# Selective-scan stage: output product and a third of the input product on GpSimd, skip term as a diagonal matmul

### What is the reference?

```python
A_bar = jnp.exp(dt_e * A)                                # dt_e = dt[..., None]
Bu = dt_e * B_coef[:, :, None, :] * xc[..., None]

def step(hst, inp):
    Ab, bu, c = inp
    hst = Ab * hst + bu
    return (hst, jnp.einsum('bds,bs->bd', hst, c))
h0 = jnp.zeros((B, D_INNER, D_STATE), x.dtype)           # D_INNER = 384, D_STATE = 16
_, ys = jax.lax.scan(step, h0, ...)
y = jnp.swapaxes(ys, 0, 1)
y = y + xc * D_skip
y = y * jax.nn.silu(z)
x = residual + y @ w_out
```

### What was edited?

The whole output product moves to GpSimd, and so does one of the three chunks of the input product; GpSimd reads both B and C from copies that ScalarE makes of the spread PSUM banks (now two banks a copy, in four buffers). VectorE makes its two chunks of the input product two steps ahead. The skip term is no longer three VectorE operations but three matmuls with a diagonal matrix diag(D), which open the accumulation of a group. The scan waits for the output product as before. The buffers `pick` and `skip` lie in a part of the weights' memory that is free in this stage.

```diff
@@ -99,7 +99,7 @@
         self.filled = nc.alloc_semaphore("tables_zeroed")
 
     FILL = 2304
-    SCRATCH = 10496
+    SCRATCH = 10944
 
     def zeroing(self, rows, words):
 
@@ -1875,12 +1875,13 @@
 
 
 
-    C, OWN = DI // 128, 1
+    C, OWN, SPREADS = DI // 128, 2, 4
     s = carve(m.scratch[:], {f"{k}{j}": (128, (C, N), F32) for j in range(2) for k in ("a", "b", "h", "y")}
-              | {f"c{j}": (128, (1, N), F32) for j in range(2)}
-              | {"pick": (96, (32,), BF16), "dtx": (128, (C, N), F32),
-                 "gated": (128, (C, N), F32)})
-    names = ("act_turn", "pick", "zero", "spread", "a", "b", "scan", "c", "y", "pool_y", "sum", "dtx", "skip", "gated", "out", "added")
+              | {f"bc{j}": (128, (2, N), F32) for j in range(SPREADS)}
+              | {"dtx": (128, (C, N), F32), "gated": (128, (C, N), F32)})
+    s |= carve(m.spare, {"pick": (96, (32,), BF16), "skip": (128, (C, 128), F32)})
+    names = ("act_turn", "pick", "zero", "skip", "spread", "a", "b", "pool_b", "scan", "bc", "y", "sum", "dtx",
+             "gated", "out", "added")
     sems = signals(nc, "mscan", *names)
     S = dict(zip(names, sems))
     bl = lambda t: t.rearrange("p (b l) -> p b l", l=L)
@@ -1894,6 +1895,7 @@
         def _(pe):
             pe.wait_ge(m.loaded, m.due)
             pe.wait_ge(S["pick"], 1)
+            pe.wait_ge(S["skip"], C)
 
             def out(g, c):
 
@@ -1908,8 +1910,7 @@
             def group(i, first):
                 def spread(q):
 
-                    pe.wait_ge(S["y"], STATES * i + q + 1)
-                    pe.wait_ge(S["pool_y"], STATES * i + q + 1)
+                    pe.wait_ge(S["bc"], STATES * i + q + 1)
                     for k in range(2):
                         last = nc.tensor.matmul(m.psum[:, 2 * (q % 2) + k, 0:N],
                                                 s["pick"][:, 16 * k + q:16 * k + q + 1].broadcast_to([96, 128]),
@@ -1917,25 +1918,26 @@
                     last.then_inc(S["spread"], 1)
 
                 def add(q):
-                    pe.wait_ge(S["y"], STATES * i + q + 3)
-                    pe.wait_ge(S["pool_y"], STATES * i + q + 3)
-                    if q == 0 and not first:
-                        pe.wait_ge(S["skip"], C * i)
+                    if q == 0:
+                        if not first:
+                            pe.wait_ge(S["gated"], i)
+                        for c in range(C):
+                            nc.tensor.matmul(m.psum[:, 4 + c, 0:N], s["skip"][:, c, :], xc[:, c, span(i, N)],
+                                             start=True, stop=False)
+                    pe.wait_ge(S["y"], STATES * i + q + SPREADS + 1)
                     for c in range(C):
                         last = nc.tensor.matmul(m.psum[:, 4 + c, 0:N], m.identity[:], s[f"y{q % 2}"][:, c, :],
-                                                start=q == 0, stop=q == STATES - 1)
+                                                start=False, stop=q == STATES - 1)
                     last.then_inc(S["sum"], 1)
 
                 spread(0)
                 spread(1)
-                if not first:
-                    out(i - 1, 0)
                 for q in range(STATES):
                     if q + 2 < STATES:
                         spread(q + 2)
                     add(q)
-                    if q == 0 and not first:
-                        out(i - 1, 1)
+                    if q < 2 and not first:
+                        out(i - 1, q)
 
             group(0, True)
             with pe.Fori(1, GROUPS) as i:
@@ -1946,53 +1948,68 @@
         @block.scalar
         def _(act):
             act.sem_inc(S["a"], 2)
+            act.sem_inc(S["bc"], 2)
             act.wait_ge(S["zero"], 2)
             with act.Fori(0, GROUPS) as i:
+                def copy(q):
+                    act.wait_ge(S["b"], STATES * i + q + 3)
+                    act.wait_ge(S["y"], STATES * i + q + 1)
+                    nc.scalar.activation(s[f"bc{q % SPREADS}"], m.psum[:, 2 * (q % 2):2 * (q % 2) + 2, 0:N],
+                                         ACT.Copy).then_inc(S["bc"], 1)
+
                 for q in range(STATES):
                     act.wait_ge(S["scan"], STATES * i + q + 1)
                     own_wait(act, S["act_turn"])
                     for c in range(C):
+                        if c == OWN:
+                            copy(q)
                         last = nc.scalar.activation(bl(s[f"a{q % 2}"][:, c, :])[:, :, 1:L],
                                                     bl(dt[:, c, span(i, N)])[:, :, 1:L],
                                                     ACT.Exp, scale=rates[:, c, q:q + 1])
                     last.then_inc(S["a"], 1)
-                    act.wait_ge(S["spread"], STATES * i + q + 1)
-                    act.wait_ge(S["pool_y"], STATES * i + q + 1)
-                    nc.scalar.activation(s[f"c{q % 2}"][:, 0, :], m.psum[:, 2 * (q % 2) + 1, 0:N],
-                                         ACT.Copy).then_inc(S["c"], 1)
 
         @block.gpsimd
         def _(pool):
-            pool.sem_inc(S["pool_y"], 2)
+            pool.sem_inc(S["y"], SPREADS)
+            pool.sem_inc(S["pool_b"], 2)
             with pool.Fori(0, GROUPS) as i:
+                def inputs(q):
+                    if q == 0:
+                        pool.wait_ge(S["dtx"], i + 1)
+                    pool.wait_ge(S["bc"], STATES * i + q + 3)
+                    pool.wait_ge(S["scan"], STATES * i + q + 1)
+                    nc.gpsimd.tensor_tensor(s[f"b{q % 2}"][:, OWN:C, :], s["dtx"][:, OWN:C, :],
+                                            s[f"bc{q % SPREADS}"][:, 0:1, :], ALU.mult).then_inc(S["pool_b"], 1)
+
+                inputs(0)
+                inputs(1)
                 for q in range(STATES):
-                    pool.wait_ge(S["c"], STATES * i + q + 1)
                     pool.wait_ge(S["scan"], STATES * i + q + 3)
                     pool.wait_ge(S["sum"], STATES * i + q + 1)
-                    nc.gpsimd.tensor_tensor(s[f"y{q % 2}"][:, OWN:C, :], s[f"h{q % 2}"][:, OWN:C, :],
-                                            s[f"c{q % 2}"].broadcast_to([128, C - OWN, N]),
-                                            ALU.mult).then_inc(S["pool_y"], 1)
+                    nc.gpsimd.tensor_tensor(s[f"y{q % 2}"], s[f"h{q % 2}"],
+                                            s[f"bc{q % SPREADS}"][:, 1:2, :].broadcast_to([128, C, N]),
+                                            ALU.mult).then_inc(S["y"], 1)
+                    if q + 2 < STATES:
+                        inputs(q + 2)
 
         @block.vector
         def _(dve):
-            for k, v in (("y", 2), ("scan", 2), ("sum", 2), ("added", 2), ("out", 2)):
+            for k, v in (("b", 2), ("scan", 2), ("sum", 2), ("added", 2), ("out", 2)):
                 dve.sem_inc(S[k], v)
             dve.wait_ge(m.loaded, m.due)
             nc.vector.tensor_copy(s["pick"], w["pick"]).then_inc(S["pick"], 1)
+            for c in range(C):
+                nc.vector.tensor_scalar(s["skip"][:, c, :], m.identity[:], w["D"][:, c:c + 1], None, ALU.mult
+                                        ).then_inc(S["skip"], 1)
             for j in range(2):
 
                 nc.vector.memset(s[f"a{j}"].rearrange("p c (b l) -> p c b l", l=L)[:, :, :, 0:1], 0.0
                                  ).then_inc(S["zero"], 1)
 
-            def skip_and_gate(g):
+            def gated(g):
                 dve.wait_ge(S["sum"], STATES * g + STATES + 2)
                 dve.wait_ge(S["out"], 2 * g + 2)
-                for c in range(C):
-                    nc.vector.scalar_tensor_tensor(out=s["gated"][:, c, :], in0=xc[:, c, span(g, N)],
-                                                   scalar=w["D"][:, c:c + 1], in1=m.psum[:, 4 + c, 0:N],
-                                                   op0=ALU.mult, op1=ALU.add).then_inc(S["skip"], 1)
-                dve.wait_ge(S["skip"], C * g + C)
-                nc.vector.tensor_tensor(s["gated"], s["gated"], gate[:, :, span(g, N)],
+                nc.vector.tensor_tensor(s["gated"], m.psum[:, 4:4 + C, 0:N], gate[:, :, span(g, N)],
                                         ALU.mult).then_inc(S["gated"], 1)
 
             def add(g, c):
@@ -2001,44 +2018,40 @@
                 nc.vector.tensor_tensor(d, m.psum[0:P, 7, 0:N], d, ALU.add).then_inc(S["added"], 1)
 
             def group(i, first):
-
+                if not first:
+                    dve.wait_ge(S["pool_b"], STATES * i + 2)
                 nc.vector.tensor_tensor(s["dtx"], dt[:, :, span(i, N)], xc[:, :, span(i, N)],
                                         ALU.mult).then_inc(S["dtx"], 1)
                 dve.wait_ge(S["dtx"], i + 1)
 
-                def spread_of(q, k, n):
-                    return m.psum[:, 2 * (q % 2) + k:2 * (q % 2) + k + 1, 0:N].broadcast_to([128, n, N])
-
                 def inputs(q):
                     dve.wait_ge(S["spread"], STATES * i + q + 1)
```

(31 more changed lines are left out.)

### Where does the old version spend its time?

The page is one execution under the profiler, slowest core; times in us unless marked ns, Lnnn a source line. Parts: engine busy times, 40 slices in busy tenths (PEclk is TensorE's granted clock), DMA queues, the critical chain, the costliest instruction groups (busy, mean ns, idle before and its releaser), DMA issues. The chain is left out here.

```text
span 3635.9 us, 43669 instructions
## 1 busy us (share of the span) xinstructions
PE 2617.7 (72%) x11238; PEld 1834.8 (50%) x11238; DVE 1699.3 (47%) x3302; ACT 994.1 (27%) x2186; POOL 651.7 (18%) x731
## 2 busy tenths in 40 slices
PE   7874888898899799697655555439999321779964
PEld 4642665653455466345333333329999111468832
DVE  2455443313899622207599999421111376111143
ACT  1242111134333322315644444212222110112201
POOL 0001000100000010000033333331110457012273
PEclk9776665697899899898799999659999655889986
DMA  4033000111000120000000000025554100035366
GB/s 169 39 123 108 0 0 0 46 45 68 0 0 0 33 72 6 17 0 8 4 1 0 0 0 0 13 68 157 146 151 122 45 23 9 0 99 146 108 65 61
DMA packets 81208, 177.49 MB, mean 49 GB/s; under 512 B 31507, under 2 KB 48610, under 8 KB 80802
## 3 DMA queue, kind: packets, MB, share of 16 engines
q1 hardware_dynamic: 60832, 147.86, 13.3%
q0 software_dynamic: 14720, 21.63, 4.7%
q10 hardware_dynamic: 5600, 7.38, 0.6%
HBM read 125.04 MB, written 51.77 MB: 49 GB/s over the span
## 5 line engine op out<-in xcount | busy, mean ns | idle before, releaser
L2583 PE MATMUL psum<-scratch,full 96*128 96x192 f32 (+1 forms) x2048 | 369.4, 346 | 39.3 <-ACT scratch L2614 39.3
L2583 PEld LDWEIGHTS psum<-scratch,full 96*128 96x128 f32 (+1 forms) x2048 | 362.0, 200 | 44.1 <-issue 43.7
L2650 DVE TENSOR_TENSOR scratch<-scratch,psum 128x192 f32<-128x192 f32 (+1 forms) x256 | 90.6, 354 | 540.5 <-ACT scratch L2624 540.5
L1972 POOL TENSOR_TENSOR scratch<-scratch 128x576 f32<-128x576 f32 x128 | 180.2, 1408 | 661.1 <-DVE scratch L2024 646.0
L2024 DVE TENSOR_TENSOR_SCAN scratch<-scratch 128x864 f32<-128x864 f32 x128 | 262.3, 2049 | 0.7
L1183 PE MATMUL psum<-scratch,weights 128*96 128x288 f32 x768 | 239.9, 437 | 20.3 <-DVE scratch L1249 20.3
L1925 PE MATMUL psum<-scratch,identity 128*128 128x288 f32 x768 | 216.4, 419 | 24.3 <-POOL scratch L1972 24.3
L1955 ACT ACTIVATE scratch<-full,rates 128x280 f32 x384 | 174.8, 518 | 124.2 <-DVE scratch L2024 121.6
L452 PE MATMUL psum<-full,weights 96*116 x384 | 137.7, 523 | 86.1 <-DVEq L480 44.6
L2554 POOL DMA_INDIRECT scratch<-rows,scratch x100 | 91.1, 911 | 589.6 <-DMA scratch<-tokens 551.8
L1925 PEld LDWEIGHTS psum<-scratch,identity 128*128 128x128 f32 x768 | 142.2, 197 | 64.5 <-issue 16.2
(11 more groups left out here) (395 smaller groups left out, 4605.4 us busy)
## 6 DMA issues: line engine op xcount, KB each, us to landing
full<-a_w SPq DMA_DIRECT2D x84, 576.0 KB, 5.8
y<-zeros SPq DMA_DIRECT2D x30, 1152.0 KB, 6.9
full<-f_W SPq DMA_DIRECT2D x16, 576.0 KB, 4.0
full<-f_Wgate SPq DMA_DIRECT2D x22, 348.0 KB, 3.5
full<-f_Wup SPq DMA_DIRECT2D x22, 348.0 KB, 4.2
full<-f_Wdown SPq DMA_DIRECT2D x22, 348.0 KB
y<-scratch ACTq DMA_DIRECT2D x50, 144.0 KB, 4.3
scratch<-patches SPq DMA_DIRECT2D x8, 864.0 KB, 4.5
```

Source lines behind the costliest of these rows:

```text
L1972: nc.gpsimd.tensor_tensor(s[f"y{q % 2}"][:, OWN:C, :], s[f"h{q % 2}"][:, OWN:C, :], s[f"c{q % 2}"].broadcast_to([128, C - OWN, N]), ALU.mu ...
L2583: last = nc.tensor.matmul(m.psum[0:chunk, (j * chunks + k) % 4, q * TILE:q * TILE + TILE], wt[:, c, k * chunk:k * chunk + chunk], s[f"x{j} ...
```

### How fast was the old version?

| | |
|---|---|
| median of 3 runs | 3628.75 us (3627.4 to 3631.44) |
| span of the profiled execution | 3635.9 us |
| VectorE busy in the span | 1699.3 us (47%) |
| GpSimd busy in the span | 651.7 us (18%) |
| first to last start of the 128 scans of this stage (L2024) | 1799.0 to 2280.4 us |
| the stage's scans (L2024), busy | 262.3 us |
| its input products on VectorE (L2015), busy | 131.3 us |
| its output products on GpSimd (L1972), busy | 180.2 us |

### What did the forecast say?

VectorE was taken as the bound at 3.30 us a step. With the change, 127 x 4.8 + 7 x 2.2 = 625 us against 481.4, 144 us more, gave 3775 us, between 3690 and 3825.

### What happened to the run time?

Run time went up by 3.7%.

The changed kernel takes 3767.41 us (median of 4 runs, 3763.61 to 3769.25) beside 3628.07 us of the kernel before: 1.0372 times as long, with a 95% interval of 1.0354 to 1.0391. It is 139 us slower.

What follows compares the result with a forecast made beforehand.

Steps and rivals of the forecast that it cites:

- What bound the kernel before: Second scan stage: VectorE runs without idle time, 3.30 us from scan to scan, with GpSimd working 1.41 us of it.
- The collision: Scan stage: VectorE's scan, fed by two SBUF tiles, and GpSimd's products add instead of overlapping; scan 1.94 us at its fastest.
- The price of a step: Steady step of the scan stage: GpSimd's 2.81 us plus scan 1.94 plus some 0.05 make 4.8 us, against 3.30 before.
- hand-over: Between GpSimd's products and VectorE's scan in each step: some 0.05 us added.
- The boundary of a group: Seven group boundaries of the stage: removed skip operations and earlier first products shorten each from 9 to an estimated 2.2 us.
- A mild collision: Rival for the scan stage: GpSimd slows the scan only mildly, step 2.9 us, kernel about 3530 us; chance of faster 0.08.
- TensorE's additions: TensorE in the scan stage: its additions stay hidden and add nothing to the step.

### Why was the prediction right?

**The main cause of the measured outcome.** The kernel became 139 us slower, 134 of them between the first and the last scan of the stage (615.5 us instead of 481.4). The change moves multiplications to GpSimd in order to relieve VectorE, and they run at the same time as VectorE's scan. Both inputs of the scan lie in SBUF, and such a VectorE operation and a GpSimd product do not overlap: each waits for the other's whole instruction. This was singled out on the changed kernel without TensorE's diag(D) matmuls and additions of y, in one run: with the scan's second operand read from PSUM and everything else the same, the stage's 128 scans span 421.7 us instead of 591.5, the scan takes 1.95 us instead of up to 3.6, and GpSimd's 288-element product 0.8 instead of 2.4. In the changed kernel GpSimd's output product, the scan and GpSimd's input product are one chain, of 4.37 us in most steps, where the step before was VectorE's 3.30 us.

**What bound the kernel before: right.** I took VectorE without idle time, 3.30 us a step, for the bound. On the kernel before, an added GpSimd product of 576 elements whose result nobody waits for pushed the step to 4.37 us, the stage from 481.4 to 614.3 us and the kernel from 3645.6 to 3762.2 us (one run), though GpSimd's own 2.8 us would have fitted into 3.30.

**The collision, read from a small row: right.** I took it from an addition of 2304 elements that VectorE finished 2.4 us after GpSimd's 5.03 us beside it, and from 0.13 us by which a scan overlapped for 0.25 us was longer than the shortest one. The same trace has a plainer row that I overlooked, the product dt * xc of 864 elements, with both inputs in SBUF (shortest, median, longest ns):

```profile
L2005 DVE TENSOR_TENSOR scratch<-full x8: 1026/1743/1984, 1796.8 to 2221.7; 128x864 f32 x7, 128x864 f32<-128x864 f32 x1
```

At 1796.82 us, with GpSimd idle, it took 1.03 us. At 2221.68 us, beside a GpSimd product that had begun at 2221.11 us and took 1.40, it took 1.74, until 0.91 us after that product's end. Among the Trainium skill's pages, SBUF — State Buffer, section "SBUF: two separate sides", says that a VectorE operation with two SBUF inputs and a GpSimd operation that reads SBUF contend for a shared port pair as an exclusive lock, and that whichever starts first keeps it for the whole instruction. The trace agrees: the scan ends 1.80 us after the product before it, and the product behind it 0.60 us after the scan. That page, section "Who interferes with whom", also exempts VectorE operations with at most one SBUF input outside the two-port modes. The trace agrees: here the scan with an operand in PSUM stayed at 1.95 us under a GpSimd product.

**The price of a step: mechanism right, size off.** I added 2.81 us of GpSimd to 1.94 us of scan and 0.05 of hand-over, 4.8 us. Each alone takes 2.01, 0.79 and 1.94 us, 4.74 in all, but GpSimd's period is 4.37. With the added product on the kernel before they are 1.39, 1.39 and 1.94, 4.72, and the step is again 4.37. In both 0.35 to 0.37 us is saved. That a blocked instruction does part of its work before its turn comes would explain it, but isn't shown; what the rows show is that the small product needs 0.60 us instead of 0.79 after the scan, and the scan 1.80 after the product before it instead of 1.94. Where I added 0.05 us for hand-over, without a row for it, some 0.35 has to be taken off. Averaged over steps 3 to 13 of the groups the period is 4.40 us.

**The boundary of a group: wrong.** I said that it would shrink from 9 to 2.2 us, by the removed skip operations and by products made early; no row stood behind the 2.2. A group lasts 78.5 us, so beyond 16 steps of 4.40 there are 8.1 us, and they were 61.5 - 16 x 3.30 = 8.7 before. Two waits hold it up. The first spreads of a group stand in TensorE's queue behind the last addition, which waits for the last output product (3.92 us of waiting below); and in front of the third scan VectorE waits for a spread again:

```profile
2255.26 1.03 DVE L2023 TENSOR_TENSOR scratch<-full 128x864 f32 x1
2260.21 1.42 DVE L2030 TENSOR_TENSOR scratch<-scratch,psum 128x576 f32<-128x576 f32 x2 [3.92 <-PE psum L1915]
2262.80 1.96 DVE L2042 TENSOR_TENSOR_SCAN scratch<-scratch 128x864 f32<-128x864 f32 x1 [1.17 <-POOL scratch L1981]
...
2266.50 2.63 DVE L2042 TENSOR_TENSOR_SCAN scratch<-scratch 128x864 f32<-128x864 f32 x1
2273.67 0.75 DVE L2030 TENSOR_TENSOR scratch<-scratch,psum 128x576 f32<-128x576 f32 x1 [4.54 <-PE psum L1915]
2274.34 0.45 DVE L2018 TENSOR_TENSOR full<-psum,full 96x288 f32 x1
2274.71 1.94 DVE L2042 TENSOR_TENSOR_SCAN scratch<-scratch 128x864 f32<-128x864 f32 x1
```

This is VectorE's timeline of the changed kernel at a boundary. VectorE takes its queue in order: the scan at 2274.71 stands behind the input product of the next step, which waits 4.54 us for a spread that TensorE holds behind the diagonal matmuls, the first addition and the first output matmuls of the last group. The skip operations that I counted as saved gained little: with them alone moved to TensorE the kernel stayed at 0.999 of before, and with them put back on VectorE in the changed kernel a group took 80.2 us instead of 78.5.

**Why the sum came out.** The step was too high by 0.4 us (127 x 0.4 = 51 us) and the boundary too low by 5.9 us (7 x 5.9 = 41 us). 127 x 4.40 + 7 x 8.1 = 615.5 us against my 625, and 3767 us against 3775. Two errors of 40 to 50 us cancelled. That the forecast came within 8 us is luck; its terms were further off. With the boundaries left at the 8.9 us that I had counted before the change, my step would have made 127 x 4.8 + 7 x 8.9 = 672 us of the stage.

**The rivals.** A mild collision with 3530 us would have needed a step of GpSimd's 2.9 us. That step, 2.8 us, exists, but only when the scan takes an operand from PSUM. The other reading, that VectorE's 143 us of waiting for TensorE's spread are the loss, has the right size by chance: with the additions left out on TensorE this wait fell by 97 us to 46, but a step stayed 4.37 us and the stage lost only 24 us (591.5 instead of 615.5). In most of that time VectorE would have stood behind GpSimd in any case. The 24 us, nearly all at the groups' boundaries, are what I missed when I took TensorE's additions for hidden. With the input product taken off GpSimd alone, which leaves less collision, the kernel is 1.0272 of before instead of 1.0372, and there this wait does show in the steps (4.09 us instead of 3.9).

**What stays open.** The run with the added product and the one with the scan's operand in PSUM are single runs; their effects of 117 and 164 us are far above the 13 us that lay at most between the highest and the lowest run of one kernel on that chip. I didn't run the output product split as before with the rest of the change, so the 2.7% that remain with the input product on VectorE are not divided between the output product's third on GpSimd and the new order of the queues.

### What carries over to other kernels?

Before work goes from VectorE to GpSimd, look at what VectorE will run at that time: if that has both inputs in SBUF, add the two engines' times instead of taking the larger; if one of its inputs is in PSUM, take the larger. A row in which both run together once, and the difference between shortest and median of an instruction that should take a fixed time, were enough here to see it before the change. When two explanations each have a number near the loss, take one away at a time: a wait that lies in the shadow of another limit can be as long as the loss and cost little (here 143 us of waiting, of which about 24 counted).

### What did the runs show of the hardware?

- A blocked instruction counts as busy. VectorE's busy time over the whole kernel is 1702.4 us now and 1699.3 before although a third of the input and of the output products left it: the scan's records hold what it stood still, 93 us more than before (355.5 against 262.3). Busy shares don't show this limit; durations beside the shortest of the same form do.
- Turns change after each instruction: in the steps shown GpSimd never ran two of its instructions while a scan stood waiting. At 2200.66 us, with the change, GpSimd issued its next product, before the output product's record ended at 2200.71, and the scan that had been open since 2199.36 still went first.
- TensorE's granted clock from 1859 to 2219 us, a mean over its levels of 1.2 and 2.4 GHz, was 0.93 before, 0.79 with the change and 0.52, nearly all at 1.2 GHz, with the diag(D) matmuls and the additions left out. TensorE was busy for 210, 216 and 76 of these 360 us, and with the change it waited 206 us of the stage for output products in front of its additions. At 0.52 a step was 4.37 us all the same, so the clock did not set the step. What part of the wait for the spread came from the lower clock of the additions was not separated.
